# Layer norm, routing by halves and experts of three layers in one block each

### Which function is being tuned?

```python
h = _layernorm(x, axis=-1) * (1 + cb) + sb          # cb, sb, gb: per batch
x = x + gb * ffn(h)
# ffn of layer 1 (8 experts); layer 0 has no h3, layer 2 has Gelu, biases and 15 + 2 shared experts
scores = x @ gate_w.T
mult, idx = _route(scores)                          # the two (layer 2: three) best experts and their weights
g = (jax.nn.one_hot(idx, E, dtype=x.dtype) * mult[..., None]).sum(axis=1)
h1 = jnp.einsum('th,efh->tef', x, w1)
h3 = jnp.einsum('th,efh->tef', x, w3)
inter = jax.nn.silu(h1) * h3 * g[:, :, None]
y = jnp.einsum('tef,ehf->th', inter, w2)
```

### What does the change do?

Layer norm, routing, turning of gates and experts become one block per layer; a semaphore stands where a block ended. Routing goes by two halves of 8 tiles, with the same operations on half the columns. On each engine the order is the one of the diff. The norm's scratch lies in the tile that later holds y, its PSUM and that of the logits in the y banks. GpSimd waits for the last normalised tile on VectorE, and then sets constants and splits the weights of the first expert, and the next as they arrive. The store of the gate rows goes by halves, each ahead of the first load that reads it.

```diff
-def route(core, layer, E, gate_w, gate_b, kind, source=None, chosen=None, weights=None):
...
+class Router:
+    def __init__(self, core, ctx, layer, E, kind, biased, ps, g):
+        tmp = lambda name, shape, dt=F32: ctx.enter_context(core.nc.sbuf_tensor(f"{name}_r{layer}", shape, dt))
+        self.E, self.kind, self.biased, self.ps, self.g = E, kind, biased, ps, g
...
+    def constants(self, pool, g_rows):
+        pool.iota(self.iota_i[:], pattern=[[1, self.E]], base=0, channel_multiplier=0).then_inc(self.iotas.sem, 1)
+        pool.memset(g_rows, 1.0).then_inc(self.iotas.sem, 1)
+    def logits(self, pe, h, k):
+        pe.wait_ge(*self.loaded(32 if self.biased else 16))
+        for t in range(k * NT // 2, (k + 1) * NT // 2):
+            mm = pe.matmul(self.ps[:, k, t % (NT // 2), :], h[:, t * P:(t + 1) * P], self.gw[:], start=True, stop=True)
+        mm.then_inc(self.full.sem, 1)
...
+    def choose(self, dve, k):
...
+        if k == 0:
+            dve.wait_ge(*self.iotas(2))
+            link(dve.tensor_copy(iota[:], self.iota_i[:]))
+        dve.wait_ge(*self.full(k + 1))
+        if self.biased:
+            dve.wait_ge(*self.loaded(32))
+            link(dve.tensor_tensor(lg, self.ps[:, k], self.gb[:].unsqueeze(1).broadcast_to([P, N, E]), ALU.add))
...
+        tiles = range(k * N, (k + 1) * N)
+        for t in tiles:
+            last = dve.max(out=self.top[:, t, :], in_=self.lg[:, t, :])
+        link(last)
+        for t in tiles:
+            last = dve.max_index(out=self.idx[:, t, :], in_max=self.top[:, t, :], in_values=self.lg[:, t, :])
+        link(last)
+        link(dve.tensor_copy(self.idx_f[:, half, :], self.idx[:, half, :]))
+        for n in range(K):
+            last = dve.tensor_tensor(hot(n), iota[:].unsqueeze(1).broadcast_to([P, N, E]),
+                                     over_e(self.idx_f[:, half, n]), ALU.is_equal)
+        link(last)
+        if kind == "softmax":
+            after_exp(dve.tensor_tensor(thin[0], val(1), val(0), ALU.subtract))
+            link(dve.tensor_scalar(thin[2], thin[1], 1.0, None, ALU.add))
+            link(dve.reciprocal(ws(0), thin[2]))
+            link(dve.tensor_tensor(ws(1), thin[1], ws(0), ALU.mult))
...
+        for n in range(K):
+            last = dve.tensor_tensor(wide[n], hot(n), over_e(ws(n)), ALU.mult)
+        link(last)
+        if K == 3:
+            link(dve.tensor_tensor(wide[1], wide[1], wide[2], ALU.add))
+        dve.tensor_tensor(self.g[:, 0:E, half].rearrange("p e t -> p t e"), wide[0], wide[1], ALU.add)\
+           .then_inc(self.ready.sem, 1)
...
-def gate_rows(core, layer, E, b2):
...
-def experts(core, layer, E, FR, FB, func, weights, b1=None, biased=True):
+def experts(core, layer, E, FR, FB, func, weights, kind, gate_w, gate_b=None, b1=None, b2=None):
...
+        own = lambda b: slice(b * S, (b + 1) * S)
+        halves = lambda k: slice(k * T // 2, (k + 1) * T // 2)
+        ln = LayerNorm(core, layer, 1, y_ps[:, 0:2, :], y_sb[:].rearrange("p b (q d) -> p (b q) d", d=P),
+                       tmp("ln_small", [P, LN_SMALL]))
+        router = Router(core, ctx, layer, choices, kind, gate_b is not None,
+                        y_ps[:, 2:4, 0:NT // 2 * choices].rearrange("p k (t e) -> p k t e", e=choices), core.g)
...
                 def load_token_weights(e, s, k):
                     if old(e, 2):
                         sp.wait_ge(*weighed((e - 2) * U + (k + 1) * U // 2))
+                    if isinstance(e, int) and e == 0:
+                        sp.wait_ge(*g_copied(2 * k + 2))
+                        sp.dma_start(core.g_rows[0:E, halves(k)], core.g_t[0:E, halves(k)]).then_inc(g_stored.sem, 16)
+                        sp.wait_ge(*g_stored(16 * k + 16))
                     half = slice(k * T // 2, (k + 1) * T // 2)
                     sp.dma_start(g_s[:, s, half], core.g_rows[bass.ds(e, 1), half].broadcast_to([P, T // 2]))\
                       .then_inc(gslot[s][k].sem, 16)
@@ -1581,7 +1534,7 @@
                     weights.load(sp, e + 1, 1 - s)
                 def window(e, s, first=False, last=False):
-                    if not last and not first:
+                    if not last:
                         load_next_weights(e, s)
                     if first and b1 is not None:
                         load_biases(e, s)
@@ -1589,9 +1542,12 @@
                     if not first and b1 is not None:
                         load_biases(e, s)
                     load_token_weights(e, s, 1)
-                    if first:
-                        load_next_weights(e, s)
+                router.load(sp, gate_w, gate_b)
+                weights.load(sp, 0, 0)
+                if b2 is not None:
+                    sp.wait_ge(*g_cleared(2))
+                    sp.dma_start(core.b2[0:E, :], b2).then_inc(b2_loaded.sem, 16)
                 run(sp, window)
             @block.gpsimd
@@ -1606,6 +1562,13 @@
                             pool.wait_ge(*down_done((e - 1) * U))
                         weights.split_w2(pool, e, s)
+                pool.wait_ge(*ln.xn_dve(B))
+                router.constants(pool, core.g[:, choices:E, :] if choices < E else core.g[:, 0:1, :])
+                pool.memset(core.g_t[:], 0.0).then_inc(g_cleared.sem, 1)
+                pool.memset(core.b2[:], 0.0).then_inc(g_cleared.sem, 1)
+                pool.wait_ge(*weights.slot[0](16 * loads))
+                weights.split_w1(pool, 0, 0)
+                weights.split_w2(pool, 0, 0)
                 run(pool, window)
             @block.tensor
@@ -1645,8 +1608,9 @@
                             down_proj(e, s, u - LAG)
                         elif not first:
                             down_proj(e - 1, 1 - s, u - LAG + U)
-                    if biased and isinstance(e, int) and e == 1:
+                    if b2 is not None and isinstance(e, int) and e == 1:
+                        pe.wait_ge(*b2_loaded(16))
                         for b in range(B):
                             pe.matmul(y_ps[:, b, :], core.b2[:], core.g_t[:, b * S:(b + 1) * S], start=False,
                                       stop=True, skip_group_check=True)
@@ -1654,6 +1618,21 @@
                         for u in range(U - LAG, U):
                             down_proj(e, s, u)
+                def turn_gates(b):
+                    pe.wait_ge(*router.ready(b // 2 + 1))
+                    for q in range(Q):
+                        mm = pe.transpose(y_ps[0:E, b, q * P:(q + 1) * P], core.g[:, 0:E, b * Q + q], core.ident[:])
+                    mm.then_inc(g_turned.sem, 1)
+                for b in range(B):
+                    ln.transpose(pe, b)
+                    if b == 2:
+                        pe.wait_ge(*ln.done(2))
+                        router.logits(pe, core.h, 0)
+                pe.wait_ge(*ln.done(B))
+                router.logits(pe, core.h, 1)
+                for b in range(B):
+                    turn_gates(b)
                 run(pe, window)
                 for b in range(B):
@@ -1691,8 +1670,30 @@
                         for u in range(U - ahead, U):
                             high(e * U + u, u)
-                for b in range(B):
-                    act.copy(h_hi[:, b * S:(b + 1) * S], core.h[:, b * S:(b + 1) * S]).then_inc(h_high.sem, 1)
+                def high_of_h(b):
+                    act.wait_ge(*ln.done(b + 1))
+                    act.copy(h_hi[:, own(b)], core.h[:, own(b)]).then_inc(h_high.sem, 1)
+                def copy_gates(b):
+                    act.wait_ge(*g_turned(b + 1))
+                    act.wait_ge(*g_cleared(2))
+                    act.copy(core.g_t[0:E, own(b)], y_ps[0:E, b, :]).then_inc(g_copied.sem, 1)
+                ln.root(act, 0)
+                for b in range(B):
+                    if b + 1 < B:
+                        ln.root(act, b + 1)
+                    ln.normalise_rest(act, b)
+                    if b:
+                        ln.modulate(act, b - 1)
+                        high_of_h(b - 1)
+                ln.modulate(act, B - 1)
+                high_of_h(B - 1)
+                for k in range(2):
+                    for n in range(router.exps_per_half()):
+                        router.exp(act, k * router.exps_per_half() + n, k)
+                    copy_gates(2 * k)
+                    copy_gates(2 * k + 1)
                 run(act, window)
                 for b in range(B):
                     act.wait_ge(*down_done(E * U - U + (b + 1) * FB))
@@ -1751,11 +1752,25 @@
                         for u in range(U - behind - 1, U):
                             low(e * U + u, u)
-                for b in range(B):
-                    t = slice(b * S, (b + 1) * S)
+                def low_of_h(b):
                     dve.wait_ge(*h_high(b + 1))
-                    dve.tensor_tensor(h_lo[:, t], core.h[:, t], h_hi[:, t].bitcast(F32), ALU.subtract)\
```

(198 more changed lines are left out.)

### What did one profiled run look like?

How to read it: one execution, slowest core, us unless ns; L and a number is a source line. 1 busy time by engine, 2 the same in 40 slices (tenths; PEclk the granted TensorE clock), 3 DMA queues, 4 the chain that set the end, 5 groups by cost and what they waited for, 6 DMA issues and landing times. The chain is left out here.

```text
span 2304.9 us, 32717 instructions
## 1 busy us (share of the span) xinstructions
PE 1914.6 (83%) x10140; PEld 1243.9 (54%) x10140; DVE 1653.8 (72%) x3079; ACT 1231.4 (53%) x2186; POOL 967.7 (42%) x1601
## 2 busy tenths in 40 slices
PE   5999999994999789995799996569969999997460
PEld 4655555552777434443577774348755555654360
DVE  4778777773999546663799994569967777775752
ACT  3666666652788535553455554345556666663330
POOL 4466666661222133332212100024357777774435
PEclk8999999996999759996899996679979999999585
DMA  4132222221220000000211000034312333333352
GB/s 150 11 32 28 28 29 28 28 24 25 103 73 28 2 9 1 1 1 13 83 61 52 27 10 3 4 101 147 120 32 26 32 35 34 32 34 24 138 144 68
DMA packets 109262, 104.80 MB, mean 45 GB/s; under 512 B 23260, under 2 KB 90647, under 8 KB 108439
## 3 DMA queue, kind: packets, MB, share of 16 engines
q1 hardware_dynamic: 105784, 94.61, 20.7%
q0 software_dynamic: 3328, 8.33, 1.2%
HBM read 74.36 MB, written 11.80 MB: 37 GB/s over the span
## 5 line engine op out<-in xcount | busy, mean ns | idle before, releaser
L774 ACT ACTIVATE probs_t<-p_ps 128x512 f32<-128x512 f32 (+3 forms) x512 | 258.0, 517 | 214.5 <-PE p_ps L650 198.1
L840 DVE TENSOR_REDUCE neg_max<-s_ps 128x1 fp32r<-128x512 f32 (+3 forms) x512 | 296.4, 579 | 71.6 <-PE s_ps L633 43.6
L1733 DVE TENSOR_TENSOR a_low_e<-weighed_e,a_high_e 128x512 fp32r<-128x512 f32 (+1 forms) x324 | 259.9, 802 | 0.3
L664 PE MATMUL o_ps<-probs_t,v 128*64 128x512 f32 (+3 forms) x1024 | 234.4, 537 | 2.3 <-POOL probs_t L526 2.1
L91 PE MATMUL up_ps<-h_high_e,w_high_e 128*128 128x512 f32 (+1 forms) x520 | 209.9, 404 | 19.5 <-DVE h_low_e L1757 19.2
L1674 ACT CAST a_high_e<-weighed_e 128x512 fp32r<-128x512 f32 (+1 forms) x324 | 199.4, 615 | 41.7 <-DVE weighed_e L1728 41.0
L646 PE MATMUL p_ps<-q_parts,k_parts_a 128*128 128x512 f32 (+3 forms) x512 | 216.4, 423 | 0.0
L1460 POOL TENSOR_TENSOR w_high_e<-w_slot_e,zeros 128x256 fp32r<-128x256 f32 (+3 forms) x49 | 63.2, 1290 | 364.4 <-PE up_ps L93 213.4
L93 PE MATMUL up_ps<-h_high_e,w_low_e 128*128 128x512 f32 (+1 forms) x520 | 206.9, 398 | 0.0
L92 PE MATMUL up_ps<-h_low_e,w_high_e 128*128 128x512 f32 (+1 forms) x520 | 206.6, 397 | 0.0
L630 PE MATMUL s_ps<-k_parts_a,q_parts 128*128 128x512 f32 (+3 forms) x512 | 184.6, 361 | 11.8 <-DVE z_inverse L854 11.5
(11 more groups left out here) (364 smaller groups left out, 4492.5 us busy)
## 6 DMA issues: line engine op xcount, KB each, us to landing
g_slot_e<-g_rows SPq DMA_DIRECT2D x66, 512.0 KB, 3.8
h_feat<-z_inverse SPq DMA_DIRECT2D x512, 32.0 KB, 2.8
slots_in<-zeros SPq DMA_DIRECT2D x16, 256.0 KB, 4.6
wq_slot<-l_wq SPq DMA_DIRECT2D x64, 64.0 KB, 2.3
wk_slot<-l_wk SPq DMA_DIRECT2D x64, 64.0 KB, 2.0
w_slot_e<-l_w SPq DMA_DIRECT2D x16, 256.0 KB, 2.8
sl_w<-l_w SPq DMA_DIRECT2D x4, 1024.0 KB, 9.7
se_xb<-slots_in SPq DMA_DIRECT2D x16, 256.0 KB, 4.5
```

Source lines behind the costliest of these rows:

```text
L664: mm = pe.matmul(o_ps[half(h), g % 2, seen(c)], core.v[:, batch(g) * Q + c, f:f + DV], pt[:, j % 4, c, seen(c)], start=c == 0, stop=c == Q ...
L774: act.activation(pt[:, j % 4, i, seen(i)], p_ps[:, i % 2, seen(i)], ACT.Exp).then_inc(probs.sem, 1)
L840: dve.tensor_reduce(nm[:, j % 2, i:i + 1], s_ps[:, i % 2, 0:keys(i)], AX_X, ALU.max, negate=True)\
L1733: dve.tensor_tensor(a_lo[:, u % 4, :], a_f[:, u % 4, :], a_hi[:, u % 4, :].bitcast(F32), ALU.subtract)\
```

### What were the times without the change?

| | |
|---|---|
| time, median of 3 | 2303.88 us (2302.92 to 2307.21) |
| profiled execution | 2306.66 us, span 2304.9 us |
| granted TensorE clock | 0.897 of full |
| busy: PE / DVE / ACT / POOL | 1914.6 / 1653.8 / 1231.4 / 967.7 us |

### Did it help?

Run time went down by 1.6%.

The changed kernel takes 2269.88 us (2268.0 to 2271.83, 4 runs) against 2305.55 us of before (2302.92 to 2311.27, 4 runs): 35.7 us less, a ratio of 0.984 with an interval of 0.982 to 0.9864.

The account below looks back on a forecast made before the run. One chain from the layer norm's start to the first expert matmul, 132 us over three layers, was taken to bound the kernel; gains of 13, 10 and 13 us, 36 less 8, gave 28 us and 2276 us, range 2264 to 2289.

Parts of the forecast that it names:

- the split of h: Before the first expert matmul: the change hides this split, which stood alone for about 1.5 us.
- the chain: Norm start to first expert matmul: 38.5, 44.3 and 49.2 us by layer would become 25.4, 34 and 36 us.
- the end of the first logits: Half the logits, 3.5 of 6.99 us, would end about 13.3 us after the start of the norm.
- the halves estimated at 4.5, 8.7 and 9.8 us: Routing on VectorE, layers 0 to 2: each half takes this long, against 6.8, 12.1 and 13.8 us whole.
- The forecast gain of 28 us: Whole kernel: 36 us gained before the first expert matmul, less 8 us taken back.
- what GpSimd's splits cost the routing: Routing: GpSimd splitting two experts' weights beside it, and VectorE's iota cast beside a memset, cost about 2 us a layer.
- 13, 10 and 13 less 6: Norm to first expert matmul: gains in layers 0, 1 and 2, less about 2 us a layer for work beside GpSimd.
- The forecast's case for a slower kernel: VectorE waits out every GpSimd split; doubled routing and late gate rows outweigh the removed stops: 2311 us; slower had chance 0.04.
- The sum: Whole kernel: 36 less 8, or 28 us gained; behind the chain it counted only layer 2's late gate rows, 2 us lost.
- the late gate rows of layer 2: Layer 2: the second half's store and load of gate rows come after the chain and cost 2 us.

### Why was the prediction right, and where its terms were off?

- **The main cause.** The kernel got 35.7 us faster (2305.55 to 2269.88 us) because waits that stood one behind another at the former block ends now run beside other work. Three of them were taken alone. With the gate's and first expert's weights loaded during the norm, and nothing else changed, the kernel before took 2292.96 us: 11.2 us less. With TensorE again waiting for the stored gate rows, the changed kernel took 10.4 us more (2280.31 us); with the logits again behind the norm, 13.3 us more (2283.21 us), of which 10.6 us lie in the stretch concerned. These sizes overlap, and some of them buy off what the change costs, so they need not add up to 35.7. What the block ends themselves cost, and the split of h, which stood alone for about 1.5 us a layer before, was not taken alone.
- **The direction and the chain were right.** The forecast was 2276 us, from a chain of norm, half the logits, two halves of routing and the turning of the last gates. Its estimate of 13.3 us to the end of the first logits measured 13.3, 13.3 and 13.5 us up to the first operation of the routing; the halves estimated at 4.5, 8.7 and 9.8 us measured 4.5, 8.8 and 9.5 us where GpSimd was quiet (the second halves). The forecast gain of 28 us counted 30 us ahead of the experts less 2 behind them; the two traces show 27.5 us ahead of them and a gain of 4.8 behind them. The two errors went opposite ways and partly hid each other, which is luck.
- **Mis-sized: what GpSimd's splits cost the routing.** For splits that now run beside the routing the forecast allowed about 2 us a layer. The first half took 7.9, 15.4 and 10.2 us, that is 3.4, 6.6 and 0.7 us above the second: 10.7 us, not 6. So the first expert matmul came 10.0, 4.1 and 13.3 us earlier, 27.5 in all, where 13, 10 and 13 less 6 were counted. Holding the second expert's split back brought that matmul forward by 2.8, 5.2 and 0.7 us, 8.7 in all, so the second split alone is most of this cost; the term should have gone with the splits' length, which is longest in layer 1. The forecast's case for a slower kernel, in which VectorE waits out every split and this outweighs the gain, had the mechanism right, but 10.7 us is far less than what joining the blocks gave.
- **Left out: the experts behind.** The sum held only losses there. In the kernel before, the second expert's split ran beside the first expert; in layer 0 a VectorE weighing of 0.69 us took 1.53 us beside it, and TensorE waited twice, 1.00 and 1.47 us, for the operation that follows the weighing. In the changed kernel that split is over before the experts begin, and layers 0 and 1 gain 3.4 and 3.1 us (196.5 to 193.0, 288.5 to 285.4). With only that split held back they went to 196.3 and 287.4 us: 3.2 of the 3.4 us and 1.9 of the 3.1 are the early split's, and in layer 0 they pay for what the routing lost. TensorE's clock is not the cause in layer 0: in the first 6 us of the expert matmuls the granted clock was 0.60 of full before, 0.79 after and 0.83 with the split held back, where the gain was gone.
- **Right in size: the late gate rows of layer 2.** The forecast counted 2 us for gate rows that are stored and loaded behind the second half of the routing; the experts there take 1.7 us longer, net of anything that the early split wins. The place is one step further on than was thought: SyncE stands by the second store for 4.6 us, and the second expert's bias, issued behind it and behind other loads, lands 4.9 us after its issue at 1493.14 us. ScalarE, whose first operation on that expert needs the bias, starts at 1498.13 us after 3.59 us of idling; the profile names no releaser there, so this is read from the times. With TensorE held until the store had landed, the experts of layer 2 took 154.5 us, as before. The timeline after, layer 2:

```profile
...
1486.29 0.27 SPq L1525 DMA_DIRECT2D g_rows<-g_t  x1
...
1490.87 0.33 SPq L1528 DMA_DIRECT2D g_slot_e<-g_rows  x1
...
1493.14 0.43 SPq L1518 DMA_DIRECT2D b_slot_e<-l_b  x1
...
1498.13 0.69 ACT L1665 ACTIVATE activated_e<-up_ps,b_slot_e 128x512 f32<-128x512 f32 x1 [3.59 <-issue]
...
```

- **The halves.** The prediction held that halving lengthens the routing, and it does: two quiet halves take 9.1, 17.5 and 19.1 us where the whole took 6.8, 12.1 and 13.8 us in the kernel before. With the routing in one pass the first expert matmul came 4.0 us earlier over the three layers, but only by layer 1 (4.5 us), where the first half meets the longest splits; in layers 0 and 2 it came 0.2 us later. Yet that kernel took 2274.98 us, 5.1 us more, for the experts behind took 7.3 us longer: with halves the first gate rows are stored and loaded while the second half is still being routed, and without them VectorE waits for these rows (1.95 and 3.02 us in layer 2). The prediction gave the halves no such worth. They do not pay everywhere: in layer 1 both stretches together took 6.6 us less in one pass.
- **Open.** The unchanged attention of layer 1 took 2.4 us less than before, and 291.1 to 294.7 us over seven traces; the unchanged scan of layer 2 took 71.7 to 74.6 us. No run settles why.

### What carries over to other kernels?

At a stop between blocks, list what each engine and queue waits for behind it (a load issued only there, a store waited out, work that needs only the first part of its input) and sum the waits that end last: here three such items were worth 10 to 13 us each over three layers. Work moved into the freed time is not free: GpSimd's splits cost the routing 10.7 us, and won about 5 us back in the experts of two layers. Cutting a chain of small operations in halves can pay without shortening it, by letting what comes behind it start on the first half; here it paid in layers 0 and 2 and cost time in layer 1, so it is worth trying layer by layer.

### What did the runs show of the hardware?

In these rows a VectorE operation on two SBUF tensors lasts until the GpSimd split operation beside it ends, however small it is. Two such operations of 64 columns took 3.11 us beside the splits in layer 1, and 0.36 us without them. MAX8, with one input, took 0.65 us in either half, though a split ran beside it in the first. One input alone does not spare an operation: the cast of the indices took 0.50 us beside a split and 0.20 us without. The timeline after, layer 1:

```profile
...
1062.09 2.07 POOL L1436 TENSOR_TENSOR w_low_e<-w_slot_e,w_high_e 128x896 fp32r<-128x896 f32 x1
...
1062.81 0.65 DVE L1354 MAX8 top_r<-logits_r 128x8 f32<-128x8 f32 x8
...
1064.13 1.04 POOL L1434 TENSOR_TENSOR w_high_e<-w_slot_e,zeros 112x512 fp32r<-112x512 f32 x1
...
1064.71 0.50 DVE L1359 CAST idx_f_r<-idx_r 128x64 f32<-128x64 uint32 x1
...
1065.24 1.26 POOL L1436 TENSOR_TENSOR w_low_e<-w_slot_e,w_high_e 112x512 fp32r<-112x512 f32 x1
1065.25 3.11 DVE L1361 TENSOR_TENSOR hot_r<-iota_r,idx_f_r 128x64 f32<-128x64 f32 x2
1066.47 1.68 POOL L1434 TENSOR_TENSOR w_high_e<-w_slot_e,zeros 128x896 fp32r<-128x896 f32 x1
1068.22 2.07 POOL L1436 TENSOR_TENSOR w_low_e<-w_slot_e,w_high_e 128x896 fp32r<-128x896 f32 x1
1068.39 1.98 DVE L1371 SCALAR_TENSOR_TENSOR wide_r<-logits_r 128x64 f32<-128x64 f32 x1
...
1079.29 0.65 DVE L1354 MAX8 top_r<-logits_r 128x8 f32<-128x8 f32 x8
...
1081.19 0.20 DVE L1359 CAST idx_f_r<-idx_r 128x64 f32<-128x64 uint32 x1
1081.42 0.36 DVE L1361 TENSOR_TENSOR hot_r<-iota_r,idx_f_r 128x64 f32<-128x64 f32 x2
...
```

The operation at 1068.39 us, whose two inputs are both the logits, ends where GpSimd's ends: 1070.37 us against 1070.29. The Trainium skill, "SBUF — State Buffer", section "SBUF: two separate sides", has the two engines share a port pair as an exclusive lock held for a whole instruction, for VectorE operations with two SBUF inputs. These rows agree: 1.98 us of wait and work stand beside a split of 2.07 us.
